# Latent attention: the last records of two query products on two halves of the array's rows, and their evictions a step later

## The chip, the cores and the metric

The program runs on one NeuronCore of a Trainium2 chip. The metric is the device time of one execution in microseconds (us). The engines are called PE (TensorE matmul), PEld (TensorE's weight loads, which run beside the matmuls), DVE (VectorE), ACT (ScalarE), POOL (GpSimd) and SP (the queue that issues most DMA transfers).

## The reference, cut to what matters

Two layers run over 1024 tokens of width 512. The change touches only the first of them, an attention over 32 heads whose queries are multiplied into a latent space of 64 dimensions; it needs 16 pairs of heads.

```python
c_q = hidden_states @ w_q_down                                   # 1024 x 192
q_nope = (c_q @ w_q_up_nope).reshape(b, s, H, DN)...             # H = 32, DN = 128
q_rope = (c_q @ w_q_up_rope).reshape(b, s, H, DR)...             # DR = 64
c_kv = hidden_states @ w_kv_down                                 # 1024 x 64
q_lat = einsum('bhsd,hdr->bhsr', q_nope, wuk)
scores = einsum(q_lat, c_kv) + einsum(rope(q_rope), rope(k_rope))
probs = softmax(causal(scores / sqrt(192)))
out_lat = einsum('bhst,btr->bhsr', probs, c_kv)
out = einsum('bhsr,hdr->bhsd', out_lat, wuv)
return out.reshape(b, s, H * DV) @ w_out
```

A rotary query of a pair of heads, and its latent query, are each a product of c_q (192 deep) with a weight of 128 columns. All such products are made precise by splitting both operands into a high part in a rounded fp32 type and a low part, and adding high x high, high x low and low x high.

## The kernel before, in words

The kernel has five stages; the change is in the second, `stage_mla` (line 237). `stage_latent` leaves c_q transposed in SBUF: the first 128 of its 192 rows as `cqa_h` and `cqa_l` (high and low), the last 64 rows twice, one copy above the other, so that 128 partitions are full: `cqb_hh` is high over high, `cqb_l` is low over low. The weight `wb_hl` has the high part of the 64 last weight rows in partitions 0 to 63 and the low part in 64 to 127. So the five matmuls of a query product are high x high, high x low, low x high for the 128 first rows, then `wb_hl` with `cqb_hh` (which is high x high plus low x high) and `wb_hl` with `cqb_l` (high x low, plus low x low, which is not needed).

`stage_mla` works in 16 rounds, one for each pair of heads (`steps`, a loop of two rounds with the first and the last written out). A round has 16 steps: step n scores one block of 128 tokens for one of the two heads (`score`, line 473), takes its row maximum (`row_max`, DVE), its exponentials (`exp`, ACT, line 661), and turns the probabilities of step n - 2 (`turn` on PE, line 497; the copies out of PSUM are `turned` on ACT and on DVE). The scores use two PSUM buffers (`sc0`, `sc1`), the turned probabilities two (`tb0`, `tb1`), and everything else shares two banks (`mb0`, `mb1`), which are counted by the semaphores `mb_read[0]` and `mb_read[1]`.

What else runs in a step, and in what order, is set by tables written out by hand: `WORK` for PE, `ACT_WORK`, `DVE_WORK`, `POOL_WORK` and `SP_WORK` (lines 284 to 296). On PE the work of a step stands behind its score and its turn, on ACT behind its exponential, on DVE behind its row maximum and copy. `OUT_BANK` and `BANK_OF` (lines 298 to 300) say which bank each piece of work uses. The pieces that matter here, for the pair that comes next, for this one and for the one before:

- `query` 0 to 3 (line 461): the four query products for the next pair, 512 columns each: two halves of the rotary query (0 and 1) at steps 5 and 6, two halves of the latent query (2 and 3) at steps 8 and 9, on banks 0, 1, 0, 1. ACT evicts a rotary half in one operation (line 640) and a latent half in two (lines 643, 644).
- `rope` : SP moves the rotary query across partitions with four DMAs for each half (line 417), and POOL rotates it with four operations for each half (lines 854 to 859). Then ACT rounds the two heads' queries (`split_query`, line 659, at steps 11 and 12) and POOL makes their low parts (line 865).
- `sums` 0 and `values` 0: the reciprocal sums are turned (line 515) and spread by eight DMAs (line 393); `values` 0 (line 517, matmuls at line 529) multiplies the first half of the probabilities with c_kv on bank 0, and DVE scales it (line 732). `split_out` (ACT, line 653) and `lower_out` (POOL, line 847) split the result.
- `out_weights` at step 11 (line 534, matmuls at 539): the pair's output weight on bank 1, rounded by ACT (line 648) and lowered by DVE (line 736).
- `out` 0 to 7 (line 542): the output products of the pair before, two of them at step 7 and two at step 10; DVE adds them to the tokens (line 740).

Of the kernel before, what the change touches and what calls it, by code (L numbers as in the profile page):

```python
# [17 lines left out]
F32R = mybir.dt.float32r  # L18
# [5 lines left out]
P = 128  # L24
S = 1024
# [3 lines left out]
BANK = 512  # L29
# [39 lines left out]
def from_one(eng, sem, value):  # L69

    if not (isinstance(value, int) and value <= 0):
        eng.wait_ge(sem, value)


def three(pe, out, terms, start=True, stop=True):

    for n, (l, r) in enumerate(terms):
        last = pe.matmul(out, l, r, start=start and n == 0, stop=stop and n == len(terms) - 1)  # L78
    return last
# [157 lines left out]
def stage_mla(nc, io, keep):  # L237

    with ExitStack() as ctx:
        al = Alloc(nc, ctx)  # L240
        pairs = keep.pairs
        nope, wuk, wuv, wout = pairs.nope, pairs.wuk, pairs.wuv, pairs.wout
        wa_f, wb_f, wq_in, wo_in = pairs.wa_f, pairs.wb_f, pairs.wq_in, pairs.wo_in
        wa_h, wa_l = al.sb("wa_h", [P, 2 * P], F32R), al.sb("wa_l", [P, 2 * P], F32R)
        wb_hl = al.sb("wb_hl", [P, 2 * P], F32R)
        q_f = [keep.late[:, 4 + e, :] for e in range(2)]
        r_f, r_sw = keep.late[:, 2, :], keep.late[:, 3, :]
        q_h = [[al.sb(f"q_h{u}{e}", [P, S], F32R) for e in range(2)] for u in range(2)]
# [12 lines left out]
        mb = [al.ps(f"mb{i}", [P, BANK]) for i in range(2)]  # L261
# [21 lines left out]

        WORK = {0: [("out", 0)], 1: [("out", 1), ("sums", 1)], 2: [("values", 1), ("latent", 0)],
                3: [("values", 2), ("out", 2)], 4: [("out", 3), ("values", 3)], 5: [("query", 0)], 6: [("query", 1)],
                7: [("out", 4), ("out", 5)], 8: [("query", 2)], 9: [("query", 3), ("sums", 0)], 10: [("out", 6), ("out", 7)],
                11: [("out_weights", 0)], 12: [("values", 0)]}
        ACT_WORK = {2: [("latent", 0)], 5: [("split_out", 1), ("query", 0)], 6: [("query", 1)], 8: [("query", 2)],
                    9: [("query", 3)], 11: [("split_query", 0), ("out_weights", 0)], 12: [("split_query", 1)],
                    13: [("split_out", 0)]}  # L290
        DVE_WORK = {0: [("invert", 1), ("out", 0)], 1: [("out", 1), ("sums", 1)], 3: [("out", 2)],
                    4: [("out", 3), ("values", 3)], 7: [("out", 4), ("out", 5)], 8: [("invert", 0)],
                    9: [("sums", 0)], 10: [("out", 6), ("out", 7)], 11: [("out_weights", 0)], 12: [("values", 0)]}
        POOL_WORK = [("lower_weights", 0), ("lower_out", 1), ("rope", 0), ("rope", 1),
                     ("split_query", 0), ("split_query", 1), ("lower_out", 0)]
        SP_WORK = [("sums", 1), ("load_q", 0), ("rope", 0), ("rope", 1), ("sums", 0), ("load_o", 0)]

        OUT_BANK = (0, 1, 0, 0, 0, 1, 0, 1)
        BANK_OF = {"sums": (0, 0), "latent": (0,), "out_weights": (1,), "out": OUT_BANK, "query": (0, 1, 0, 1),
                   "values": (0, 1, 1, 1)}  # L300

# [11 lines left out]
        def works(table, rnd, n):  # L313

            return [w for w in table.get(n, ()) if pair_of(*w) in kept(shape_of(rnd))]

        def reads(rnd, kind, k):

            b = BANK_OF[kind][k]
            same = lambda r: [w for n in range(NS) for w in works(WORK, r, n)  # L320
                              if BANK_OF[w[0]][w[1]] == b and w not in (("values", 1), ("values", 2))]
            if not isinstance(rnd, int):
                return rnd * len(same(1)) + (reads(1, kind, k) - len(same(1)))
            return sum(len(same(r)) for r in range(-1, rnd)) + same(rnd).index((kind, k)) + 1
# [57 lines left out]
        with nc.Block() as block:  # L382
# [63 lines left out]
            def _(pe):  # L446
                def bank_free(rnd, kind, k):

                    from_one(pe, mb_read[BANK_OF[kind][k]], reads(rnd, kind, k) - 1)
# [11 lines left out]
                def query(rnd, r, k):  # L461

                    t, h = QUERIES[k]
                    if k == 0:
                        pe.wait_ge(wsplit, 4 * r + 4)
                    bank_free(rnd, "query", k)
                    cols, half = slice(t * P, (t + 1) * P), slice(h * BANK, (h + 1) * BANK)
                    three(pe, mb[k % 2][:], [
                        (wa_h[:, cols], keep.cqa_h[:, half]), (wa_h[:, cols], keep.cqa_l[:, half]),
                        (wa_l[:, cols], keep.cqa_h[:, half]), (wb_hl[:, cols], keep.cqb_hh[:, half]),  # L470
                        (wb_hl[:, cols], keep.cqb_l[:, half])]).then_inc(qp, 1)

                def score(p, n, u):
                    i, e = n // 2, n % 2
# [67 lines left out]
                def out(rnd, p, j):  # L542
# [3 lines left out]
                    if j == 0:  # L546
                        pe.wait_ge(mb_read[1], reads(rnd - 1, "out_weights", 0))
                    bank_free(rnd, "out", j)
                    rows = slice(j * P, (j + 1) * P)
                    three(pe, mb[OUT_BANK[j]][:], [(ol_h[:, rows], wo_h[:]), (ol_h[:, rows], wo_l[:]),  # L550
                                             (ol_l[:, rows], wo_h[:])]).then_inc(op, 1)
# [69 lines left out]
            def _(act):  # L621
                def latent(rnd, r, k):
                    act.wait_ge(wlat_ps, r + 1)
                    act.wait_ge(wq_in, (r + 1) * (16 * NWQ))
                    for w, m, c, ok in ((wa_f, P, 0, wlat_ev), (wb_f, 64, P, mb_read[0])):
                        act.copy(w[:, 0:P], mb[0][0:m, c:c + P]).then_inc(ok, 1)

                    act.wait_ge(wlat_ev, r + 1)
                    act.wait_ge(mb_read[0], reads(rnd, "latent", 0))
                    from_one(act, qp, 4 * r)  # L630
                    act.copy(wa_h[:], wa_f[:]).then_inc(wsplit, 1)
                    act.copy(wb_hl[0:64, :], wb_f[:]).then_inc(wsplit, 1)

                def query(rnd, r, k):
# [44 lines left out]
                def run(rnd, n, u):  # L679
                    for kind, k in works(ACT_WORK, rnd, n):  # L680
                        if kind == "split_query":
                            split_query(rnd, rnd + 1, k, u)
                        else:
                            work[kind](rnd, rnd + pair_of(kind, k), k)
# [30 lines left out]
            def _(dve):  # L715
# [22 lines left out]
                def out(rnd, p, j):  # L738
                    dve.wait_ge(op, 8 * p + j + 1)
                    dve.tensor_tensor(keep.x[:, j, :], mb[OUT_BANK[j]][:], keep.x[:, j, :],  # L740
                                      ALU.add).then_inc(mb_read[OUT_BANK[j]], 1)

# [1542 lines left out]
def program(nc, io, out):  # L2285
    with ExitStack() as ctx:
# [13 lines left out]
        with ExitStack() as layer0:  # L2300
            a0 = Alloc(nc, layer0)
            keep.cos, keep.sin = keep.late[:, 0, :], keep.late[:, 1, :]
            keep.cqa_h, keep.cqa_l = a0.sb("cqa_h", [P, S], F32R), a0.sb("cqa_l", [P, S], F32R)
            keep.cqb_hh, keep.cqb_l = a0.sb("cqb_hh", [P, S], F32R), a0.sb("cqb_l", [P, S], F32R)
            keep.k_h, keep.k_l = a0.sb("k_h", [P, S], F32R), a0.sb("k_l", [P, S], F32R)
            keep.k2_h, keep.k2_l = a0.sb("k2_h", [P, S], F32R), a0.sb("k2_l", [P, S], F32R)
            keep.ckv = a0.sb("ckv", [P, ST, KVL])
            keep.x_in = a0.sem("a_x_in0")
            keep.pairs = PairWeights(a0, io)
            stage_latent(nc, io, keep)  # L2310
            stage_mla(nc, io, keep)
# [69 lines left out]
```

## Time and profile before

| | us |
|---|---|
| median of 3 runs | 1504.21 (1502.7 to 1506.7) |
| the profiled execution | 1504.59 |
| its span, first to last instruction | 1502.8 |
| PE busy | 1422.0 |
| DVE busy | 940.4 |
| ACT busy | 813.0 |
| POOL busy | 524.8 |

The page gives each engine's busy time, then forty slices of the span, the DMA queues, and groups of instructions by line with what released them. The trace behind it can be read as a timeline of one engine: the start of an instruction, its length, and in square brackets how long the engine stood idle before it and what ended that. A matmul's length is modelled and reaches into the next one; the distance between two starts is what it takes of PE's time. Shapes are partitions x elements; 128\*64 behind MATMUL is rows x columns of the weights.

### The profile page before, as it was taken

How to read it: one execution, taken by the hardware profiler on the slowest of the kernel's cores; microseconds unless marked ns; L12 is line 12 of the kernel's file. 1: busy time of each engine (PE TensorE's matmuls, PEld its weight loads, DVE VectorE, ACT ScalarE, POOL GpSimd, SP SyncE). 2: the span in 40 equal slices, each digit the busy share in tenths (PEclk: the TensorE clock that was granted, in tenths of full speed). 3: DMA queues.
4: the chain of work that ended last, by engine and by line, in shares of the span. 5: the costliest groups of instructions: out<-in, count | busy, mean ns of one | idle time of the engine just before them, and what ended most of it. 6: DMA issues, size and time to landing. Idle time of an engine off the chain costs nothing. (4 is left out here: it accounts for less than half of the span.)

```text
span 1502.8 us, 23934 instructions
## 1 busy us (share of the span) xinstructions
PE 1422.0 (95%) x8048; PEld 1011.7 (67%) x8048; DVE 940.4 (63%) x1530; ACT 813.0 (54%) x1730; POOL 524.8 (35%) x487
## 2 busy tenths in 40 slices
PE   5699999999999999999978998999999999999996
PEld 4567776776777776677656874555555558888885
DVE  4456655655665555566677647766666437777967
ACT  3566666666666565676543422565655665333433
POOL 0144454434445333444031144514041024444542
PEclk9799999999999999999989998999999999999999
DMA  5233344233334333333410044524335032000000
GB/s 183 75 44 45 46 52 53 33 51 39 42 48 53 38 47 48 43 40 41 88 57 1 1 57 71 84 32 71 45 59 121 14 131 108 1 0 1 7 22 28
DMA packets 61665, 75.90 MB, mean 51 GB/s; under 512 B 20640, under 2 KB 42144, under 8 KB 60704
## 3 DMA queue, kind: packets, MB, share of 16 engines
q1 hardware_dynamic: 57248, 64.55, 24.6%
q0 software_dynamic: 4352, 10.49, 4.9%
q8 instruction: 40, 0.66, 0.2%
q14 instruction: 25, 0.20, 0.0%
HBM read 42.49 MB, written 2.10 MB: 30 GB/s over the span
## 5 line engine op out<-in xcount | busy, mean ns | idle before, releaser
L1666 ACT ACTIVATE l_probs<-l_banks 128x512 f32<-128x512 f32 (+3 forms) x366 | 165.8, 495 | 137.1 <-PE l_banks L1610 91.4
L1706 DVE TENSOR_REDUCE pm<-l_sm 128x2 f32<-128x1024 f32 (+1 forms) x192 | 178.5, 956 | 93.2 <-PE l_sm L1580 60.8
L666 ACT ACTIVATE probs<-sc,nmax 128x128 f32<-128x128 f32 (+7 forms) x256 | 190.1, 743 | 72.3 <-DVE nmax L750 68.8
L750 DVE TENSOR_REDUCE nmax<-sc 128x1 f32<-128x128 f32 (+7 forms) x256 | 193.6, 756 | 32.4 <-PE sc L493 26.9
L674 ACT COPY pt<-tb 128x512 f32<-128x512 f32 (+3 forms) x256 | 129.4, 505 | 151.3 <-PE tb L507 150.3
L507 PE MATMUL tb<-ident,probs 128*128 128x128 f32 x1152 | 172.6, 275 | 2.0 <-ACT pt L674 1.1
L78 PE MATMUL sc<-k_h,q_h 128*128 128x512 f32 (+4 forms) x384 | 144.4, 376 | 10.4 <-DVE q_l L774 8.4
L507 PEld LDWEIGHTS tb<-ident,probs 128*128 128x128 f32 x1152 | 132.0, 141 | 13.5 <-DVE pt L758 3.8
L1607 PE MATMUL l_banks<-qk_bufs 128*128 128x512 f32 (+3 forms) x366 | 135.8, 413 | 2.4 <-DMA qk_bufs<-mT 2.0
L529 PE MATMUL mb<-pt,ckv 128*64 128x512 f32 (+2 forms) x736 | 131.7, 493 | 3.2 <-DVE x_tok L740 2.9
L78 PE MATMUL sc<-k_h,q_l 128*128 128x512 f32 (+4 forms) x384 | 132.4, 345 | 0.0
L78 PE MATMUL sc<-k_l,q_h 128*128 128x512 f32 (+4 forms) x384 | 132.3, 345 | 0.0
L1576 PE MATMUL l_sm<-qk_bufs 128*128 128x512 f32 (+3 forms) x384 | 114.0, 380 | 10.7 <-DVE pm L1706 7.1
L747 DVE TENSOR_TENSOR sc<-sc,mask 128x128 f32<-128x128 f32 x160 | 47.4, 296 | 121.6 <-PE sc L78 121.3
L1607 PEld LDWEIGHTS l_banks<-qk_bufs 128*128 128x128 f32 x366 | 68.7, 193 | 58.4 <-ACT l_probs L1666 34.8
L740 DVE TENSOR_TENSOR x_tok<-mb,x_tok 128x512 f32<-128x512 f32 x120 | 81.0, 686 | 36.7 <-PE mb L78 36.5
L78 PEld LDWEIGHTS sc<-k_h,q_h 128*128 128x128 f32 x384 | 72.7, 189 | 45.5 <-issue 17.7
L529 PEld LDWEIGHTS mb<-pt,ckv 128*64 128x64 f32 x736 | 47.6, 136 | 67.6 <-issue 57.0
L847 POOL TENSOR_TENSOR ol_l<-ol_f,ol_h 128x512 fp32r<-128x512 f32 x31 | 40.1, 1292 | 148.3 <-ACT ol_h L653 148.2
L2117 POOL TENSOR_TENSOR wall_l<-gated_late,wall_h 128x512 fp32r<-128x512 f32 x44 | 57.1, 1319 | 97.9 <-ACT wall_h L2023 97.9
L2176 DVE RECIPROCAL late<-late 128x512 f32<-128x512 f32 x27 | 90.5, 3352 | 0.8
L865 POOL TENSOR_TENSOR q_l<-late,q_h 128x1024 fp32r<-128x1024 f32 x30 | 71.3, 2377 | 46.9 <-ACT q_h L659 46.9
(289 smaller groups left out, 3094.4 us busy)
## 6 DMA issues: line engine op xcount, KB each, us to landing
gated_late<-in_gated SPq DMA_DIRECT2D x11, 768.0 KB, 13.4
wout<-in_w_out SPq DMA_DIRECT2D x16, 512.0 KB, 4.4
late<-late SPq DMA_DIRECT2D x128, 64.0 KB, 2.0
rb<-rT SPq DMA_DIRECT2D x248, 32.0 KB, 4.5
qk_bufs<-late SPq DMA_DIRECT2D x96, 64.0 KB, 5.0
qk_bufs<-late POOLq DMA_DIRECT2D x96, 64.0 KB, 5.6
nope_t<-in_nope_by_dim SPq DMA_DIRECT2D x16, 192.0 KB, 3.9
late<-in_gated SPq DMA_DIRECT2D x3, 768.0 KB, 7.8
```

Source lines behind the costliest of these rows:

```text
L78: last = pe.matmul(out, l, r, start=start and n == 0, stop=stop and n == len(terms) - 1)
L507: last = pe.transpose(tb[TB[g]][:, b, :], probs[n % 4][:, (j0 + b) * P:(j0 + b + 1) * P], keep.ident[:])
L529: last = pe.matmul(mb[g][64 * e:64 * e + 64, off:BANK], keep.ckv[:, j, :], pt[g][:, e, j, off:BANK], start=(j == 0), stop=(j == 4 * g + 3))
L666: act.activation(prob_row(n, s), score_row(n)[0], ACT.Exp, bias=nmax[:, s:s + 1], accum_out=ssum[:, n:n + 1]).then_inc(exped, 1)
L674: act.copy(pt[i // 4][:, e, j0:j0 + nb, (i % 4) * P:(i % 4 + 1) * P], tb[TB[g]][:, 0:nb, :]).then_inc(pt_act, 1)
L740: dve.tensor_tensor(keep.x[:, j, :], mb[OUT_BANK[j]][:], keep.x[:, j, :], ALU.add).then_inc(mb_read[OUT_BANK[j]], 1)
L750: dve.tensor_reduce(nmax[:, n % 4:n % 4 + 1], row, axes, ALU.max, negate=True).then_inc(negmax, 1)
L1576: last = pe.matmul(dst[:, par, 0:w], query_cols(b, s, i * P, P), keys(b, 2 * s + par)[:, c0:c0 + w], start=True, stop=not diagonal)
L1607: last = pe.matmul(dst[:, 0:w], keys(b, h)[:, j * P:(j + 1) * P], query_cols(b, h // 2, q0, w), start=True, stop=not diagonal)
L1666: act.activation(probs[(NC * g + c) % RING][:, h, 0:w], e_slot(g, n)[:, 0:w], ACT.Exp).then_inc(exped, 1)
L1706: dve.tensor_reduce(pm[g % 2][:, :, s, i, half], slot(("m", g, n))[:, :, 0:w], AX.X, ALU.max, negate=True).then_inc(freed, 1)
L2176: dve.reciprocal(den[:], den[:]).then_inc(rec_ok, 1)
```

## The change

The fifth matmul of the query products is made on half of the array's rows. Queries 0 and 2 stop after four matmuls; queries 1 and 3 are followed by two matmuls with 64 contracted rows each: rows 0 to 63 finish bank 0 with `wb_hl`'s high half, rows 64 to 127 finish bank 1 with `wb_again`, a second copy of that half which ACT writes into partitions 64 to 127. So bank 0 of each couple is complete only behind the second product, and ACT evicts both products of a couple at the step of the second one: 0 and 1 at step 6, 2 and 3 at step 9. `sums` 0 goes from step 9 to step 10, `values` 0 from step 12 to step 13, `split_out` 0 on ACT from 13 to 14, and `out` 6 and 7 swap their banks.

```diff
-        wb_hl = al.sb("wb_hl", [P, 2 * P], F32R)
+        wb_hl, wb_again = al.sb("wb_hl", [P, 2 * P], F32R), al.sb("wb_again", [P, 2 * P], F32R)
...
-                7: [("out", 4), ("out", 5)], 8: [("query", 2)], 9: [("query", 3), ("sums", 0)], 10: [("out", 6), ("out", 7)],
-                11: [("out_weights", 0)], 12: [("values", 0)]}
-        ACT_WORK = {2: [("latent", 0)], 5: [("split_out", 1), ("query", 0)], 6: [("query", 1)], 8: [("query", 2)],
-                    9: [("query", 3)], 11: [("split_query", 0), ("out_weights", 0)], 12: [("split_query", 1)],
-                    13: [("split_out", 0)]}
+                7: [("out", 4), ("out", 5)], 8: [("query", 2)], 9: [("query", 3)], 10: [("sums", 0), ("out", 6), ("out", 7)],
+                11: [("out_weights", 0)], 13: [("values", 0)]}
+        ACT_WORK = {2: [("latent", 0)], 5: [("split_out", 1)], 6: [("query", 0), ("query", 1)], 9: [("query", 2), ("query", 3)],
+                    11: [("split_query", 0), ("out_weights", 0)], 12: [("split_query", 1)], 14: [("split_out", 0)]}
...
-                    9: [("sums", 0)], 10: [("out", 6), ("out", 7)], 11: [("out_weights", 0)], 12: [("values", 0)]}
+                    10: [("sums", 0), ("out", 6), ("out", 7)], 11: [("out_weights", 0)], 13: [("values", 0)]}
...
-        OUT_BANK = (0, 1, 0, 0, 0, 1, 0, 1)
+        OUT_BANK = (0, 1, 0, 0, 0, 1, 1, 0)
...
-                        (wa_l[:, cols], keep.cqa_h[:, half]), (wb_hl[:, cols], keep.cqb_hh[:, half]),
-                        (wb_hl[:, cols], keep.cqb_l[:, half])]).then_inc(qp, 1)
+                        (wa_l[:, cols], keep.cqa_h[:, half]), (wb_hl[:, cols], keep.cqb_hh[:, half])], stop=False)
+                    if k % 2:
+                        first, second = slice(0, BANK), slice(BANK, S)
+                        pe.matmul(mb[0][:], wb_hl[0:64, cols], keep.cqb_l[0:64, first], start=False, stop=True).then_inc(qp, 1)
+                        pe.matmul(mb[1][:], wb_again[64:128, cols], keep.cqb_l[64:128, second], start=False, stop=True).then_inc(qp, 1)
...
                     act.copy(wa_h[:], wa_f[:]).then_inc(wsplit, 1)
+                    act.copy(wb_again[64:128, :], wb_f[:])
                     act.copy(wb_hl[0:64, :], wb_f[:]).then_inc(wsplit, 1)
```

From here on the lines of `stage_mla` behind the added ones stand two or three further down. On PE, what follows the second couple (the end of step 9, and step 10; `sc` are scores, `mb0<-ident,rinv` is `sums`, `wo_h,ol_h` an output product). Before:

```order
L78 MATMUL mb1<-cqb_hh,wb_hl 128x512
L78 MATMUL mb1<-cqb_l,wb_hl 128x512
L72 REGISTER_ALU
L515 MATMUL mb0<-ident,rinv 8x128
L72 REGISTER_ALU
L78 MATMUL sc0<-k_h,q_h10 128x512
```

With the change:

```order
L78 MATMUL sc0<-k_h,q_h10 128x512
L78 MATMUL sc0<-k_l,q_h10 128x512
L78 MATMUL sc0<-k_h,q_l10 128x512
L78 MATMUL sc0<-k_h,q_h10 128x256
L78 MATMUL sc0<-k_l,q_h10 128x256
L78 MATMUL sc0<-k_h,q_l10 128x256
L509 MATMUL tb0<-ident,probs0 128x128 x4
L509 MATMUL tb1<-ident,probs0 128x128
L72 REGISTER_ALU
L517 MATMUL mb0<-ident,rinv 8x128
L72 REGISTER_ALU
L78 MATMUL mb1<-wo_h,ol_h 128x512
```

The score of step 10 now follows the couple directly, `sums` stands behind that score and its turn, and the first output product of step 10 writes bank 1 (it wrote bank 0).

On ACT, steps 8 to 10 (`probs` are exponentials, `late<-mb` the evictions of the latent query, `pt<-tb` the copies of turned probabilities). Before:

```order
L643 ACTIVATE late<-mb0 64x512
L644 ACTIVATE late<-mb0 64x512
L673 REGISTER_ALU
L674 COPY pt0<-tb1 128x4x128
L662 REGISTER_ALU
L666 ACTIVATE probs1,ssum<-sc1,nmax0 128x640
L637 REGISTER_ALU
L643 ACTIVATE late<-mb1 64x512
L644 ACTIVATE late<-mb1 64x512
```

With the change:

```order
L677 COPY pt0<-tb1 128x4x128
L665 REGISTER_ALU
L669 ACTIVATE probs1,ssum<-sc1,nmax0 128x640
L640 REGISTER_ALU
L72 REGISTER_ALU
L646 ACTIVATE late<-mb0 64x512
L647 ACTIVATE late<-mb0 64x512
L640 REGISTER_ALU
L646 ACTIVATE late<-mb1 64x512
L647 ACTIVATE late<-mb1 64x512
```

All four evictions stand behind step 9's exponential; in the same way both rotary evictions stand behind step 6's.

On PE, steps 12 and 13 (`tb<-ident,probs` are turns, `mb0<-pt0,ckv` is `values` 0). Before:

```order
L507 MATMUL tb0<-ident,probs2 128x128 x4
L505 REGISTER_ALU
L507 MATMUL tb1<-ident,probs2 128x128 x2
L72 REGISTER_ALU
L529 MATMUL mb0<-pt0,ckv 64x512 x2
L529 MATMUL mb0<-pt0,ckv 64x384 x2
L529 MATMUL mb0<-pt0,ckv 64x256 x2
L529 MATMUL mb0<-pt0,ckv 64x128 x2
L72 REGISTER_ALU
L78 MATMUL sc1<-k2_h,q_h11 128x512
```

With the change:

```order
L509 MATMUL tb0<-ident,probs3 128x128 x4
L507 REGISTER_ALU
L509 MATMUL tb1<-ident,probs3 128x128 x2
L72 REGISTER_ALU
L531 MATMUL mb0<-pt0,ckv 64x512 x2
L531 MATMUL mb0<-pt0,ckv 64x384 x2
L531 MATMUL mb0<-pt0,ckv 64x256 x2
L531 MATMUL mb0<-pt0,ckv 64x128 x2
L72 REGISTER_ALU
L78 MATMUL sc0<-k_h,q_h10 128x512
```

`values` 0 stood between the turn of step 12 (`probs2`) and the score of step 13; it now stands behind the turn of step 13 (`probs3`).

## Rows read from the trace of the kernel before

**Rows 1.** The page, busy time of PE: us (share of span), instructions.

```profile
PE 1422.0 (95%) x8048; PEld 1011.7 (67%) x8048; DVE 940.4 (63%) x1530; ACT 813.0 (54%) x1730; POOL 524.8 (35%) x487
```

**Rows 2.** One round: length, busy us (instructions) of PE, PEld, DVE, ACT, POOL; PEclk, DMA.

```profile
316.30:360.50 44.20, 43.95 (x258) 31.66 (x256) 26.04 (x50) 28.13 (x65) 18.97 (x14) 1.00 0.37 45
```

**Rows 3.** PE's timeline: query 1's last matmul in two rounds, step 10's first output product.

```profile
287.75 0.39 PE L78 MATMUL mb<-cqb_l,wb_hl 128*128 128x512 f32 x1
287.98 0.40 PE L78 MATMUL sc<-k_h,q_h 128*128 128x512 f32 x1
...
296.97 0.48 PE L78 MATMUL mb<-wo_h,ol_h 128*128 128x512 f32 x1
...
331.93 0.39 PE L78 MATMUL mb<-cqb_l,wb_hl 128*128 128x512 f32 x1
```

**Rows 4.** Timeline of PE and PEld around the output weights (step 11).

```profile
299.49 0.71 PE L507 MATMUL tb<-ident,probs 128*128 128x128 f32 x5
300.13 1.08 PE L539 MATMUL mb<-wout,wuv 128*64 128x512 f32 x4
301.13 0.19 PEld L78 LDWEIGHTS sc<-k_h,q_h 128*128 128x128 f32 x1 [0.81 <-issue]
301.47 0.39 PE L78 MATMUL sc<-k_l,q_h 128*128 128x512 f32 x1
```

**Rows 5.** PE's timeline in the first stage: from 128 to 64 weight columns.

```profile
18.76 0.39 PE L78 MATMUL pj<-xT_h,wd_l 128*128 128x512 f32 x1
18.99 0.40 PE L78 MATMUL pj<-xT_h,wd_h 128*64 128x512 f32 x1
```

**Rows 6.** ACT's timeline: evictions (L640, L643), exponentials of steps 6 and 9, first rounding.

```profile
286.67 0.60 ACT L640 ACTIVATE late<-mb 128x512 f32<-128x512 f32 x1
287.75 0.69 ACT L666 ACTIVATE probs<-sc,nmax 128x512 f32<-128x512 f32 x1
288.43 0.59 ACT L640 ACTIVATE late<-mb 128x512 f32<-128x512 f32 x1
295.14 0.80 ACT L666 ACTIVATE probs<-sc,nmax 128x640 f32<-128x640 f32 x1
295.92 0.58 ACT L643 ACTIVATE late<-mb 64x512 f32<-64x512 f32 x1
301.98 1.05 ACT L659 CAST q_h<-late 128x1024 fp32r<-128x1024 f32 x1
```

**Rows 7.** Timeline of ACT and POOL: the split of the next pair's query weights.

```profile
321.50 0.40 ACT L632 CAST wb_hl<-wb_f 64x256 fp32r<-64x256 f32 x1
322.78 0.72 POOL L839 TENSOR_TENSOR wb_hl<-wb_f,wb_hl 64x256 fp32r<-64x256 f32 x1
```

**Rows 8.** Timeline of SP and POOL: rope's eight DMAs, first and last of eight operations.

```profile
287.29 5.00 SPq L417 DMA_DIRECT2D late<-late  x8
291.22 1.29 POOL L854 TENSOR_TENSOR late<-late 128x512 f32<-128x512 f32 x1 [3.08 <-DMA late<-late]
300.62 1.28 POOL L859 TENSOR_TENSOR late<-late 64x512 f32<-64x512 f32 x1
```

**Rows 9.** DVE's timeline: step 9's maximum, lowering of the output weight, step 12's copy.

```profile
294.28 0.82 DVE L750 TENSOR_REDUCE nmax<-sc 128x1 f32<-128x640 f32 x1
303.55 0.69 DVE L736 TENSOR_TENSOR wo_l<-mb,wo_h 128x512 fp32r<-128x512 f32 x1 [2.37 <-ACT wo_h L648]
305.15 0.41 DVE L758 COPY pt<-tb 128x256 f32<-128x256 f32 x1
```

**Rows 10.** PE's timeline: `values` 0, step 13's score and turn, step 14's score.

```profile
303.30 2.38 PE L529 MATMUL mb<-pt,ckv 128*64 128x512 f32 x16
305.60 0.50 PE L78 MATMUL sc<-k_h,q_h 128*128 128x512 f32 x1
307.01 0.82 PE L507 MATMUL tb<-ident,probs 128*128 128x128 f32 x6
307.59 0.48 PE L78 MATMUL sc<-k_h,q_h 128*128 128x512 f32 x1
```

## The prediction

> **What bounds the kernel now.** I read the page's busy times first: PE is at work for 1422.0 of 1502.8 us, 95% [rows 1]. A mean can hide stages, so next the table by stretches: in one round of the attention PE is busy for 43.95 of 44.20 us at the full granted clock (1.00, its 2.4 GHz level), while ACT, the next engine, is for 28.13 [rows 2]. A round takes 331.93 - 287.75 = 44.18 us [rows 3], and the timeline shows PE's starts following each other almost without a hole. So PE bounds a round, and the obvious reading of the change is that 32 matmuls leave it. But a busy PE in a fixed order only means that the others come in time. The question is how closely, and that I read from the timelines of ACT, DVE and POOL at the places that the change moves.
>
> Three things are just in time there. Step 10's first output product starts at 296.97 [rows 3], and step 9's evictions run from 295.92, a little over half a microsecond each [rows 6]. POOL's last rope operation ends at 300.62 + 1.28 = 301.90, and ACT's rounding of the query, which waits for it, starts at 301.98 [rows 8, 6]. DVE's copy of step 12, which frees the buffer for step 13's turn, ends at 305.15 + 0.41 = 305.56, and PE comes to that turn at 307.01, because `values` 0 has kept it busy from 303.30 to 305.60 [rows 9, 10].
>
> **The matmuls.** The fifth matmul of a query takes 287.98 - 287.75 = 0.23 us of PE [rows 3]. A round has four of them, 0.92; the change makes two couples, each of two half matmuls side by side. If a couple's end costs one such slot, PE is spared 2 x 0.23 = 0.46 a round, 7.4 in 16 rounds. No row shows matmuls on 64 of the rows, so I bound it. Nothing extra is the lower bound: going from 128 to 64 weight columns in the first stage, the next matmul starts 18.99 - 18.76 = 0.23 later, as always [rows 5]. The upper bound is the output weights, products of two column halves side by side [rows 4]: the five turns before them take (0.71 - 0.27) / 4 = 0.11 each if the last one lasts 0.27 like a single turn, so the next could start at 300.04 and starts at 300.13, 0.09 late; the weights of the score behind are loaded only at 301.13, with the score itself, whose second matmul follows after 0.34 in place of 0.23, another 0.11. With both on entry and on exit a switch costs 0.40, and a couple's end 0.63 against 0.46: PE loses 0.17 a couple. I take 0.40, because the output weights are a real pair side by side and the first stage's matmuls are not. The Trainium skill (TensorEngine Tiling (Array Packing), Key Properties) says that changing the tiling mode drains TensorE. By that rule PE alone would lose 32 x 0.17 = 5.4 us, without it it would gain 7.4; rows 4 bear it out and rows 5 do not.
>
> **Step 10's output product.** Step 9's exponential starts at 295.14, behind its maximum (294.28 + 0.82) [rows 6, 9]. With the first couple 0.17 later and query 2 without its fifth matmul, 0.23 earlier, it moves to 295.08. ACT then has four evictions where it had two, the other two having run a step before. The first starts 0.78 behind the exponential (295.92 - 295.14), and four take 4 x 0.59 = 2.36: they end at 298.22. The output product now writes bank 1, which is query 3's, the last one evicted, so with some 0.1 of signal it starts at 298.3, not at 296.97: **+1.35**. Without any switch cost it is 0.40 less, +0.95. Queued behind it on PE is all of step 11, so its score, its exponential and what ACT has behind that come 1.35 later: the rounding of the query from 301.98 to 303.33.
>
> **The rope.** Query 0 was evicted at 286.67, in step 5. Now it waits for step 6's exponential, which moves 0.23 earlier with PE and ended 288.43 - 287.75 = 0.68 behind its start: eviction at 288.20, **+1.53** [rows 6]. SP's DMAs start right behind it (286.67 + 0.60 to 287.29), POOL starts when they land, at 291.22, having waited 3.08, and has eight operations back to back up to 301.90 [rows 8]. Nothing in this chain has slack or gets shorter, so it ends at 303.43 and the rounding starts at 303.5. Two chains of different make meet at one place within 0.2; hence the delay there, +1.5, hardly depends on the price of the switch.
>
> **`values` 0.** On ACT the output weight is rounded behind that query; DVE's lowering waits for it (it already stands idle 2.37 for it), and behind that come step 12's maximum and copy [rows 9]. All moves by 1.5: the copy ends at 305.56 + 1.5 = 307.06. PE was to fill this time with `values` 0, but that now stands behind step 13's turn, whose last two blocks need the copy. They start at 307.1, take 0.22, then the switch 0.09 and `values` 0, 305.60 - 303.30 = 2.30 [rows 10], and step 14's score starts at 309.71 in place of 307.59: **+2.12 a round**. From there to the next round's step 5 PE works without slack, so the next round starts as much later.
>
> **Costs taken at nothing.** ACT's extra copy, 0.40 like its twin (321.50): the weights are complete at 323.50, and the queries run some 5 us later [rows 7, 3]. `sums` 0 a step later: its DMAs have the step that `values` 0 was given, and the next pair's output weights, behind them in SP's queue, are due a round later. `split_out` 0 a step later ends close to the next round's first output product; I leave it at 0 and in the range.
>
> **The sum.** Rounds 0 to 14 make queries: 15 x 2.12 = 31.8. Round 0 has no output products of a pair before it, so less to cover waits with: up to as much again, +2. The last round makes no queries and pays part of the later `values` 0 and its split, +1. Together about +35 on the profiled execution's own 1504.59 (0.4 above the median of 1504.21): **1540 us**. Bounds: with a free switch and the chains 0.3 shorter, 1.8 a round, 15 x 1.8 = 27 and nothing at the ends, 1532; with each chain 0.5 longer, 2.6 a round and 4 at the ends, 1548.
>
> **The rivals.**
> - *The two halves run one after the other* (the change does not do what it says). Each couple costs 0.23 more; step 10's output product comes 0.23 later still, which then leads the rope: some 15 x 0.2 = 3 on top, 1543. For it: no row shows row halves; against it: the column halves do run in pairs [rows 4]. 0.12; time alone cannot tell it from my forecast, the trace can.
> - *Only the bank wait counts*: the rope has slack elsewhere and the turn of step 13 is not held up, so that a round gains 1.35: 15 x 1.35 = 20, 1525. Against it, 301.90 and 301.98 lie too close [rows 6, 8]. 0.11.
> - *PE alone counts, and each switch costs 0.40*: 1504.6 + 5.4 = 1510. It needs the evictions in time. 0.04. This is how the skill's rule would decide.
> - *PE alone counts and the switch is free* (the other side): 32 x 0.23 = 7.4 less, 1497. It decides if ACT is done with the four evictions when PE comes to the output product, which from 295.9 to 297.0 leaves under 0.28 for each; they take 0.59 [rows 6]. 0.05.
>
> **How the numbers follow.** My forecast has 0.68, its size between 1532 and 1548. The range takes in the serial halves and the bank wait alone, 1523 to 1550; the two PE cases, 0.09, and some error of size stay outside. A measurement of this kernel tells about 0.3%, 4.5 us, from no change. Faster by more: most of the last rival, 0.04. Within: the rest of it and half of the third, 0.03. Slower: 0.93.
>
> **What would show it.** In the changed profile: the two half matmuls starting within a few hundredths of each other (or 0.23 apart, for the serial rival); their weight loads not ahead of them; PE idle about 1 us before step 10's first output product, with ACT's eviction as its releaser; POOL's first rope operation waiting longer, some 4.6 in place of 3.08; PE idle before the turn of step 13 on DVE's copy; a round of 46.3 in place of 44.18. If rounds are shorter than 44, or ACT's second rounding does not come later, the argument is wrong; if the round is near 45.5, only the bank wait was right.

## The result

| | before | with the change |
|---|---|---|
| median of 4 runs, us | 1504.22 (1502.7 to 1506.7) | 1548.12 (1544.15 to 1548.63) |
| the profiled execution, us | 1504.59 | 1548.34 |
| its span, us | 1502.8 | 1546.5 |

The changed kernel is slower by a ratio of 1.0288, 95% interval 1.0276 to 1.0301: 43.9 us. The forecast was 1540 in a range of 1523 to 1550.

### The profile page after: what moved, and what is told of

It is laid out like the page before. It is cut to its first block and busy times, and to the rows that moved or that the text cites. A ratio compares the mean times of both kernels' runs of the same rounds, so it can differ in the third digit from the quotient of the medians.

```text
span 1546.5 us, 23950 instructions
## 1 busy us (share of the span) xinstructions
PE 1437.7 (93%) x8048; PEld 1005.3 (65%) x8048; DVE 941.5 (61%) x1530; ACT 822.1 (53%) x1746; POOL 524.1 (34%) x487
## 5 line engine op out<-in xcount | busy, mean ns | idle before, releaser
L1610 PEld LDWEIGHTS l_banks<-qk_bufs 128*128 128x128 f32 x366 | 68.7, 193 | 58.3 <-ACT l_probs L1669 34.8
```

Source lines behind the costliest of these rows:

```text
L1610: last = pe.matmul(dst[:, 0:w], keys(b, h)[:, j * P:(j + 1) * P], query_cols(b, h // 2, q0, w), start=True, stop=not diagonal)
```

## The profile after

The page's busy times, which answer to [rows 1]:

```profile
PE 1437.7 (93%) x8048; PEld 1005.3 (65%) x8048; DVE 941.5 (61%) x1530; ACT 822.1 (53%) x1746; POOL 524.1 (34%) x487
```

PE's share is lower, and its busy time is 15.7 us longer, although its 32 couples end in half matmuls. Now the round. The split of the next query weights is a mark that comes once a round on ACT; a line's own view gives its first and its last start, before and after:

```profile
L631 ACT CAST wa_h<-wa_f x16: 404/404/406, 39.0 to 674.6; 128x256 fp32r<-128x256 f32 x16
```

```profile
L633 ACT CAST wa_h<-wa_f x16: 404/404/406, 38.7 to 715.3; 128x256 fp32r<-128x256 f32 x16
```

The 15 intervals between them were 635.6 us and are 676.6: 41.0 of the 43.7 us lie there. One by one, from ACT's timeline: the first (the prologue's end and the begin of round 0) 22.71 before, 25.25 after; round 0 38.56 and 45.26; the 13 others 44.18 each and 46.62 in the median (46.55 to 46.69). To set the round of [rows 3] beside one of the changed kernel, take 18.70 off the times of the latter (its split stands at 295.71, that of before at 277.01). PE's timeline of that round; the first couple's end is the two rows that read `cqb_l`, the second stands the same at 313.86:

```profile
305.99 0.40 PE L78 MATMUL mb<-cqb_hh,wb_hl 128*128 128x512 f32 x1
306.31 0.50 PE L472 MATMUL mb<-cqb_l,wb_hl 64*128 64x512 f32 x1
306.32 0.49 PE L473 MATMUL mb<-cqb_l,wb_again 64*128 64x512 f32 x1
306.75 0.50 PE L78 MATMUL sc<-k_h,q_h 128*128 128x512 f32 x1
307.08 0.40 PE L78 MATMUL sc<-k_l,q_h 128*128 128x512 f32 x1
...
317.03 0.50 PE L78 MATMUL mb<-wo_h,ol_h 128*128 128x512 f32 x1 [0.76 <-ACT late L647]
...
325.86 0.44 PE L509 MATMUL tb<-ident,probs 128*128 128x128 f32 x2 [0.68 <-DVE pt L761]
326.23 2.37 PE L531 MATMUL mb<-pt,ckv 128*64 128x512 f32 x16
328.54 0.50 PE L78 MATMUL sc<-k_h,q_h 128*128 128x512 f32 x1
...
333.91 1.06 PE L509 MATMUL tb<-ident,probs 128*128 128x128 f32 x8 [0.29 <-ACT pt L677]
```

There are three holes: before step 10's output product, before the last blocks of step 13's turn (neither was there in [rows 3, 10]), and a small one before the turn of step 14's probabilities, which PE makes at step 0 of the next round. Who makes them late is read on the three other engines. ACT, where L643 evicts the rotary query, L646 and L647 the latent one:

```profile
306.93 1.09 ACT L643 ACTIVATE late<-mb 128x512 f32<-128x512 f32 x2
...
313.79 0.79 ACT L669 ACTIVATE probs<-sc,nmax 128x640 f32<-128x640 f32 x1 [0.17 <-DVE nmax L753]
...
316.39 0.59 ACT L647 ACTIVATE late<-mb 64x512 f32<-64x512 f32 x1
...
321.90 0.19 ACT L669 ACTIVATION_READ_ACCUMULATOR probs<-sc,nmax 128x1 f32 x1
322.22 1.05 ACT L662 CAST q_h<-late 128x1024 fp32r<-128x1024 f32 x1
...
332.67 0.61 ACT L656 CAST ol_h<-ol_f 128x512 fp32r<-128x512 f32 x1
333.18 0.58 ACT L677 COPY pt<-tb 128x512 f32<-128x512 f32 x1
```

POOL's first and last rope operation, and DVE's copy of step 12:

```profile
311.49 1.30 POOL L857 TENSOR_TENSOR late<-late 128x512 f32<-128x512 f32 x1 [4.65 <-DMA late<-late]
...
320.86 1.28 POOL L862 TENSOR_TENSOR late<-late 64x512 f32<-64x512 f32 x1
```

```profile
325.39 0.41 DVE L761 COPY pt<-tb 128x256 f32<-128x256 f32 x1
```

In the times of before: the exponential of step 9 starts at 295.09, the last latent eviction ends at 298.28, the rotary one starts at 288.23, the query's rounding at 303.52, the copy ends at 307.10. In [rows 6, 9] the exponential was at 295.14, the rotary eviction at 286.67, the rounding at 301.98, the copy's end at 305.56, and POOL's wait in [rows 8] 3.08 where it is 4.65. The rounding of the query starts at 322.22 behind two things that end within 0.05 of each other: ACT's exponential of step 11 (321.90 + 0.19 = 322.09), which the wait at step 10 has made late, and POOL's last rope operation (320.86 + 1.28 = 322.14).

## The experiments

My theory was the one on record: step 10's bank, the rope behind the late rotary eviction, and the late `values` 0 make the loss; PE's own account of the halves is small. Its rivals here: the row halves themselves cost the time, or one of the three moves alone. All times of one kernel are set against runs of the kernel before on the same chip. The round is the median of the 13 intervals of its profile, of which before has 44.18.

| kernel | median us | ratio (95%) | prologue | round 0 | round |
|---|---|---|---|---|---|
| with the change | 1548.12 | 1.0288 (1.0276 to 1.0301) | 25.25 | 45.26 | 46.62 |
| order alone | 1548.90 | 1.0289 (1.0272 to 1.0306) | 22.71 | 44.86 | 46.84 |
| half matmuls alone | 1526.35 | 1.0150 (1.0133 to 1.0167) | 23.01 | 38.95 | 45.65 |
| late rotary eviction alone | 1520.36 | 1.0111 (1.0094 to 1.0128) | 22.70 | 41.48 | 44.95 |
| late latent eviction alone | 1529.01 | 1.0172 (1.0155 to 1.0189) | 22.71 | 40.34 | 45.65 |
| late `values` 0 alone | 1529.11 | 1.0179 (1.0162 to 1.0196) | 22.72 | 41.70 | 45.74 |
| change, `values` 0 back | 1537.23 | 1.0219 (1.0202 to 1.0236) | 25.25 | 40.83 | 46.15 |
| change, `out` 6 and 7 a step later | 1550.59 | 1.0310 (1.0290 to 1.0330) | 25.25 | 45.05 | 46.62 |
| change, PE kept at work in round 0 | 1548.11 | 1.0302 (1.0285 to 1.0319) | 25.26 | 42.57 | 46.63 |
| before, PE kept at work in the prologue | 1505.67 | 1.0017 (1.0008 to 1.0026) | 21.56 | 38.87 | 44.18 |

**The order without the halves.** The change with this undone, and without ACT's extra copy:

```diff
-                        (wa_l[:, cols], keep.cqa_h[:, half]), (wb_hl[:, cols], keep.cqb_hh[:, half])], stop=False)
-                    if k % 2:
...
+                        (wa_l[:, cols], keep.cqa_h[:, half]), (wb_hl[:, cols], keep.cqb_hh[:, half]),
+                        (wb_hl[:, cols], keep.cqb_l[:, half])]).then_inc(qp, 1)
```

> The change's order, tables and banks, but every query keeps its fifth full matmul and no half matmul is made. Theory (the late evictions and the late `values` 0 cost the time, the halves do not): PE has no switch, so a couple is 0.17 cheaper than with the change, but the round hangs on ACT, POOL and DVE: POOL's last rope operation, and with it the query's rounding, stays 1.5 later than before, and a round stays at 46.3 to 46.6. Time 1543 to 1549, within 0.3% of the change's 1548. Rival 'the row halves cost the time': the order alone is free, 1504 to 1508. Rival 'half and half' (each switch counts in full besides): 1548 - 32 x 0.17 = 1542 or less.

1548.90, the whole loss: the new order makes it, without the halves and without the second copy of the weights. The round is even 0.22 longer than with them; with a full fifth matmul in query 2, the wait at step 10 is 0.95 in place of 0.76:

```profile
315.28 0.50 PE L78 MATMUL mb<-wo_h,ol_h 128*128 128x512 f32 x1 [0.95 <-ACT late L643]
```

What the halves so save in a round, 13 x 0.22 = 2.9 us, they lose in the prologue, which with full matmuls is 22.71 as before.

**The half matmuls without the order.** Before, with the fifth matmul of every query on 64 rows:

```diff
-                        (wa_l[:, cols], keep.cqa_h[:, half]), (wb_hl[:, cols], keep.cqb_hh[:, half]),
-                        (wb_hl[:, cols], keep.cqb_l[:, half])]).then_inc(qp, 1)
+                        (wa_l[:, cols], keep.cqa_h[:, half]), (wb_hl[:, cols], keep.cqb_hh[:, half])], stop=False)
+                    pe.matmul(mb[k % 2][:], wb_hl[0:64, cols], keep.cqb_l[0:64, half], start=False, stop=True).then_inc(qp, 1)
```

> The order of the kernel before; the fifth matmul of every query runs on rows 0 to 63 alone, with the same 512 columns (it leaves out only low x low, as the change does). So PE makes no fewer slots, and goes four times a round to half rows and back. Theory (a switch there and back costs 0.40, drain and bare weight load): the stretch from the fourth matmul to the next product's start is 0.40 longer, 64 x 0.40 = 25.6 in all, PE being the bound: about 1528, 1518 to 1532 where waits swallow a part. Rival 'the switch is free, what the couple pays is something else': 1504 to 1506. Rival 'only the drain, the weight load hides': 64 x 0.09 to 0.11 x 2 = 6 to 14, 1510 to 1518.

1526.35. PE's timeline around one of them:

```profile
291.43 0.40 PE L78 MATMUL mb<-cqb_hh,wb_hl 128*128 128x512 f32 x1
291.76 0.49 PE L471 MATMUL mb<-cqb_l,wb_hl 64*128 64x512 f32 x1
292.18 0.50 PE L78 MATMUL sc<-k_h,q_h 128*128 128x512 f32 x1
292.51 0.39 PE L78 MATMUL sc<-k_l,q_h 128*128 128x512 f32 x1
```

From the fourth matmul to the score's second are 1.08 us; at 0.23 for each of three steps it would be 0.69. So there and back costs 0.39, on PE, with nothing else late. Three of four in a round cost that, and the one that `sums` follows, 0.29: 1.46, and the round is 1.47 longer. This is the price that the forecast took from the output weights, 0.40 [rows 4]. The Trainium skill (TensorEngine Tiling (Array Packing), Key Properties) says that a change of the tiling mode drains TensorE, and this run agrees, with 0.39 us for there and back. How much of it is the drain, and how much that the half's weights are loaded only together with its matmul (at 291.75; elsewhere in this chain a load starts with the matmul before), is not told apart. That a step from 128 to 64 weight columns cost nothing [rows 5] says nothing about half the rows.

**Each move alone.** Three kernels with full matmuls; first the rotary eviction:

```diff
-        ACT_WORK = {2: [("latent", 0)], 5: [("split_out", 1), ("query", 0)], 6: [("query", 1)], 8: [("query", 2)],
+        ACT_WORK = {2: [("latent", 0)], 5: [("split_out", 1)], 6: [("query", 0), ("query", 1)], 8: [("query", 2)],
```

> The kernel before with one thing moved: ACT evicts query 0 at step 6, behind that step's exponential, together with query 1. No half matmuls, everything else unchanged. Theory: the four DMAs and POOL's rope start 1.5 to 1.8 later, the query's rounding too, and the exponential and the copies of step 12 behind it; but `values` 0 still stands at step 12 and hides most of it: a round of 44.3 to 44.8, time 1506 to 1516. Rival 'the rope sets the round': the whole delay counts, 15 x 1.5 = 23, 1524 to 1530. Rival 'the rope has slack': 1503 to 1506.

1520.36, above the forecast, below 'the rope sets the round'. The rounding came 1.71 later, as said. I had taken `values` 0 as cover for what is behind it and looked at DVE's copy alone. On ACT the exponential of step 12 stands behind the rounding too, and step 14's score waits for it, as PE's weight loads show:

```profile
313.06 0.19 PEld L78 LDWEIGHTS sc<-k_h,q_h 128*128 128x128 f32 x1 [0.34 <-ACT probs L666]
```

That score comes 0.54 late and the next 0.74. Of this 0.15 was there already at step 7: the output product on query 0's bank starts 0.40 behind its turn, where it was 0.25, since that bank is read later too. So the rope has two ways to hold up PE; with `values` 0 closing the first, the second makes some 0.6 of the 0.77 that a round loses here. Then the latent eviction:

```diff
-... 8: [("query", 2)],
-                    9: [("query", 3)], 11: ...
+... 9: [("query", 2), ("query", 3)], 11: ...
-        OUT_BANK = (0, 1, 0, 0, 0, 1, 0, 1)
+        OUT_BANK = (0, 1, 0, 0, 0, 1, 1, 0)
```

and `sums` 0 from step 9 to 10.

> The kernel before (full matmuls) with the second couple alone treated as in the change: query 2 evicted at ACT's step 9 with query 3, `sums` 0 at step 10, banks of `out` 6 and 7 swapped; the rope and `values` 0 as before. Theory: step 10's first output product waits for ACT's four evictions, 1.4 to 1.6 us, and nothing else is late, so a round is longer by just that: 45.6 to 45.8, time 1525 to 1530. Rival 'the four evictions are covered': 1503 to 1506. Rival 'this alone is the change's loss': 1545 to 1550.

1529.01 and a round of 45.65. The output product waits for the evictions, and the wait stays in the round whole:

```profile
306.66 0.50 PE L78 MATMUL mb<-wo_h,ol_h 128*128 128x512 f32 x1 [0.94 <-ACT late L643]
```

The third kernel has `sums` 0 at step 10, `values` 0 at 13, `split_out` 0 at 14, and the banks swapped, with all evictions of queries where they were:

> The kernel before (full matmuls, all evictions of queries at their old steps) with `sums` 0 at step 10, `values` 0 at step 13, `split_out` 0 at step 14 and the banks of `out` 6 and 7 swapped. Theory: PE reaches step 13's turn 2.3 us earlier, 304.71 in the time of the round shown of before, and waits for DVE's copy that ends at 305.56, so 0.85 a round, up to 1.3 with what ACT's later `split_out` adds: 45.0 to 45.5, and 2 to 4 more in round 0, where that idle time comes with the lower clock: 1518 to 1528. Rival 'a late `values` 0 costs only together with the late rope': 1504 to 1508. Rival 'it costs all the 2.3 us that it took to cover': 1538 to 1543.

1529.11, round 45.74: above the 45.0 to 45.5 that I gave. The wait for DVE is there, 0.44 by the record,

```profile
315.90 0.44 PE L507 MATMUL tb<-ident,probs 128*128 128x128 f32 x2 [0.44 <-DVE pt L758]
```

but something ahead of it was missing from my account. With the banks swapped, step 10's second output product stands on the bank of `sums` 0, one piece behind it, and waits until DVE has read that:

```profile
308.00 0.50 PE L78 MATMUL mb<-wo_h,ol_h 128*128 128x512 f32 x1 [0.19 <-DVE rT L724]
```

That makes step 11 some 0.6 late, DVE's copy too, and step 14's score 1.30 late where I had 0.85. In the change this wait hides behind that for the evictions. The rest comes at the turn of step 14's probabilities, where PE waits 0.28 for ACT.

The three moves alone cost 0.77, 1.47 and 1.56 a round, together 3.80; in the change they cost 2.44, and with full matmuls 2.66. They are no terms to be added: the last two kernels have the later `sums` 0 and the swapped banks in common, and the rope and the bank wait reach the same turn and the same exponential.

**One part of the change undone.** First `values` 0:

```diff
-                11: [("out_weights", 0)], 13: [("values", 0)]}
+                11: [("out_weights", 0)], 12: [("values", 0)]}
...
-                    11: [("split_query", 0), ("out_weights", 0)], 12: [("split_query", 1)], 14: [("split_out", 0)]}
+                    11: [("split_query", 0), ("out_weights", 0)], 12: [("split_query", 1)], 13: [("split_out", 0)]}
```

> The change with one part undone: `values` 0 on PE and DVE goes back to step 12, `split_out` 0 to step 13 (`sums` 0 stays at step 10, halves, evictions and banks stay). Theory: `values` 0 again covers 2.3 us of PE's wait for DVE's copy, so only the wait for ACT's four evictions at step 10 (1.35) and the two switches (0.34) are left: a round of 45.6 to 45.9, some 0.75 less than the change's 46.63; time 1533 to 1540. In round 0, where PE stood idle for 2.69 us before that turn and its clock fell to 0.50, the wait should be about gone and the clock stay at 1.00. Rival 'the late values 0 costs nothing by itself': 1546 to 1549. Rival 'it is all of the loss': 1504 to 1512.

1537.23, as expected in total and not in its make. The round falls by 0.47 only, to 46.15; the wait for DVE's copy is gone, but the exponential of step 12 has taken its place, as with the late rope alone, and the wait of 0.76 at step 10 is as it was:

```profile
323.89 0.50 PE L78 MATMUL sc<-k_h,q_h 128*128 128x512 f32 x1 [0.25 <-ACT probs L669]
```

Round 0 falls by 4.43. Then the bank wait:

```diff
-... 10: [("sums", 0), ("out", 6), ("out", 7)],
-                11: [("out_weights", 0)], ...
+... 10: [("sums", 0)],
+                11: [("out", 6), ("out", 7), ("out_weights", 0)], ...
```

> The change with the two output products of step 10 (`out` 6 and 7) moved to step 11, ahead of the output weights, on PE and DVE; all else as changed. So PE does not stand waiting for ACT's evictions at step 10. Theory (two chains of different make meet at step 13's turn: without the one the rope still holds it): the wait at step 10 goes, the one at step 13 grows by about as much: round 46.0 to 46.6, time 1538 to 1548. Rival 'the bank wait is the loss, the rest follows from it': the round falls by 1.35, time 1525 to 1530.

1550.59: no gain, and a round of 46.62, that of the change to the hundredth (one of the 13 took 49.38; of that below). The hole at step 10 is gone; one of 0.41 has come before step 11's turn, for ACT's copy behind the evictions, and the one before step 13's turn is 0.84 where it was 0.68. Ahead of the rounding ACT now stands idle 2.33 for POOL, where in the change it was 0.13 (322.09 to 322.22):

```profile
328.19 0.44 PE L509 MATMUL tb<-ident,probs 128*128 128x128 f32 x2 [0.84 <-DVE pt L761]
```

```profile
324.55 1.05 ACT L662 CAST q_h<-late 128x1024 fp32r<-128x1024 f32 x1 [2.33 <-POOL late L862]
```

Of two chains that end at one place, taking one away gains nothing: without the bank wait the rope alone holds the round where it was. The reverse, the new order with the rotary query evicted early, was not run.

**Round 0 and the clock.** Round 0 and the prologue lose 9.2 us, a fifth of the whole. PE's timeline of the changed kernel's round 0 at the same turn, and the table by stretches (length, busy us of PE, PEld, DVE, ACT, POOL, then PEclk, DMA share, GB/s):

```profile
88.64 1.08 PE L509 MATMUL tb<-ident,probs 128*128 128x128 f32 x4 [2.69 <-ACT pt L677]
90.12 0.69 PE L509 MATMUL tb<-ident,probs 128*128 128x128 f32 x2 [0.39 <-DVE pt L761]
90.74 4.54 PE L531 MATMUL mb<-pt,ckv 128*64 128x512 f32 x16
```

```profile
86.00:88.00 2.00, 0.00 (x0) 0.00 (x0) 0.00 (x0) 1.51 (x3) 0.73 (x2) 1.00 0.72 46
88.00:90.00 2.00, 1.08 (x4) 0.71 (x4) 1.95 (x4) 0.73 (x3) 2.00 (x1) 0.66 0.75 79
90.00:92.00 2.00, 1.88 (x6) 0.82 (x8) 1.39 (x3) 2.00 (x4) 0.08 (x2) 0.50 0.70 247
```

PE has no output products in this round, comes to the turn early and waits 2.69 us. Behind that the granted clock is 0.50, the level of 1.2 GHz, and `values` 0, which takes 2.37 at 1.00, takes 4.54. To see whether the idle time does it, ten matmuls that nobody reads were put into that hole:

```diff
+                        if isinstance(rnd, int) and rnd == 0 and n == 13:
+                            bank_free(0, "values", 0)
+                            for _ in range(10):
+                                pe.matmul(mb[0][:], keep.cqa_h[:, 0:P], keep.cqa_h[:, 0:BANK], start=True, stop=True)
```

> The change, with ten matmuls of 128x512 more in round 0 alone, between the score of step 13 and its turn, into `mb0`, which nothing uses there (`values` 0 writes over them); the outputs are as before. They fill 10 x 0.23 = 2.3 of the 2.69 us for which PE stood idle there. Theory (the idle time lets the clock fall, and that is what makes `values` 0 take 4.54 in place of 2.3): granted clock 1.00 from 88 to 96, `values` 0 in 2.3, round 0 43.0 in place of 45.26, all other rounds the same: time 2 us less, 1545 to 1547, hardly to be told in the total. Rival 'the slow `values` 0 has another cause' (its data or PSUM): 4.5 stays, and round 0 stays 45.3.

```profile
85.25 2.56 PE L567 MATMUL mb<-cqa_h 128*128 128x512 f32 x10
88.15 0.63 PE L509 MATMUL tb<-ident,probs 128*128 128x128 f32 x4 [0.34 <-ACT pt L681]
...
90.00 2.37 PE L531 MATMUL mb<-pt,ckv 128*64 128x512 f32 x16
```

The clock stays at 1.00, `values` 0 takes 2.37, round 0 is 42.57. So the slow `values` 0 comes from the idle time; that is one profile of each kernel, but the two others with such a hole (2.87 us with the order alone, 2.69 with `out` 6 and 7 a step later) are at 0.50 behind it too. The total, though, is 1548.11, the same as without the ten matmuls and above the 1545 to 1547 that I expected: in its profile one later round takes 47.35, and 2.36 us come back behind the last split, some 1.5 of it in a stretch in the last round (below).

The same was tried on the kernel before, where PE stands idle for 2.91 and for 8.44 us around the first queries:

```diff
+                        if n == 5:
+                            fill(6)
                         run(-1, n)
+                    fill(34)
+
+                def fill(count):
+                    for _ in range(count):
+                        pe.matmul(tb[0][:, 0:4, :], keep.cqa_h[:, 0:P], keep.cqa_h[:, 0:BANK], start=True, stop=True)
```

> The kernel before, with 40 matmuls of 128x512 more ahead of round 0, whose results nobody reads: 6 before the first query product, into the 2.91 us for which PE waits there, and 34 behind the last, into the 8.44 us before round 0's first score; the outputs are as before. Theory (PE's idle time lets the clock fall, and round 0 begins at 0.50): 34 x 0.23 = 7.8 us fit in the idle time; the clock is at 1.00 from about 43 on; from round 0's first score at 56.3 to 65, work of 8.6 us at the low level takes less, by 2 to 4 us as far as the exponentials allow, and the queries 1 less: time 1498 to 1502, and all later rounds 44.18. Rival 'round 0's start hangs on ACT and DVE': 1503 to 1506 at the same granted clock of 1.00. Rival 'the matmuls are at the low clock themselves and come in the way': 34 x 0.43 = 14.6, 6 us too long: 1508 to 1512.

1505.67, 1.0017 (1.0008 to 1.0026): a miss, and very slightly slower rather than faster. By stretches:

```profile
41.00:46.00 5.00, 4.93 (x22) 4.05 (x22) 0.00 (x0) 2.34 (x4) 0.04 (x1) 1.00 0.46 123
...
56.00:58.00 2.00, 1.45 (x13) 1.21 (x11) 1.09 (x3) 0.81 (x4) 0.00 (x0) 1.00 0.00 0
58.00:60.00 2.00, 2.00 (x10) 1.53 (x9) 0.72 (x2) 1.17 (x7) 0.00 (x0) 0.51 0.00 0
```

The queries run at 1.00 (0.60 from 41 to 46 in before), and the first interval is 1.15 shorter. But PE's waits of 1.96 and 0.49 us around the first scores remain, behind them the clock is down at 58, and the start of round 0 runs at the low level after all; behind the last split 1.4 us more are lost. What makes the whole slightly slower stays open. No kernel of this study beats the one before.

## Why the prediction was right, and where it was off

*The order makes the loss, not the halves.* Shown: order alone costs the same 1.0289 as the whole. With the order of before, the half matmuls cost 1.0150 by themselves; behind the waits of the new order their price is hidden, and a round is 0.22 shorter with them.

*The halves run side by side.* They start 0.01 apart (306.31, 306.32); the serial rival is out. *A couple's end costs 0.63 against 0.46:* from the fourth matmul to the score's second are 1.09 us; with the two plain fifth matmuls of before it would be 4 x 0.23 = 0.92. 0.17 more, as forecast, and 0.39 for a switch in a kernel of its own. The two PE rivals, 1510 and 1497, needed evictions in time.

*The chain of step 10:* output product forecast for 298.3, is at 298.33. The exponential ahead of it 295.08, is 295.09. *The rope:* eviction 288.20, is 288.23; POOL's wait 4.6, is 4.65; rounding 303.5, is 303.52. *`values` 0:* copy's end 307.06, is 307.10; the turn's last blocks 307.1, are at 307.16; step 14's score 309.71, is at 309.84. So the delay there is 2.25 in place of 2.12.

*The sum* is where it was off: 43.7 us on the span, and the forecast's terms make 31.8 + 3 = 34.8. The forecast's own bounds were 1532 to 1548, and 1548.12 stands at the upper one. That it fits is in part luck: the bound stood for 2.6 a round and 4 at the ends, and measured are 2.44 a round and some 7 at the ends. Three terms were too small.

- **A cost taken at nothing: `split_out` 0 a step later.** On ACT it now stands ahead of the copy that the turn of step 14's probabilities waits for (332.67, 333.18), PE's third hole. Every kernel here with `split_out` at step 14 has a wait of 0.28 to 0.30 there in every second round and 0.17 to 0.21 in the others, those with it at step 13 one of 0.05 to 0.08 and at most 0.01. They are the same kernels that have `values` 0 at step 13; the two were not tried apart. With that and the 0.13 above a round pays 2.44, not 2.12: 13 x 0.32 = 4.2 us.
- **Round 0: forecast 2.12 + 2, measured 6.70.** The reason given, less work as cover, was right; the size missed what the idle time does to the clock, 4.54 - 2.37 = 2.2 us. The kernel with PE kept at work shows that part: 2.69 less, which leaves 4.01 of the 4.12 forecast.
- **The prologue: forecast 0, measured 2.54.** Round 0's first score waits for the rope of the first pair, which DVE makes, and the rope for the first rotary eviction. Before:

```profile
43.92 0.60 ACT L640 ACTIVATE late<-mb 128x512 f32<-128x512 f32 x1 [4.19 <-PE mb L78]
48.42 0.69 DVE L765 TENSOR_TENSOR late<-late 128x512 f32<-128x512 f32 x1 [12.37 <-DMA late<-late]
```

With the change:

```profile
41.58 0.79 PE L78 MATMUL mb<-cqa_h,wa_h 128*128 128x512 f32 x1 [3.45 <-POOL wb_hl L842]
46.12 1.09 ACT L643 ACTIVATE late<-mb 128x512 f32<-128x512 f32 x2 [6.19 <-PE mb L473]
50.63 0.69 DVE L768 TENSOR_TENSOR late<-late 128x512 f32<-128x512 f32 x1 [14.91 <-DMA late<-late]
```

Counted from the split (at 39.01 and 38.68), the eviction was at 4.91 and is at 7.44, 2.53 later, and the rope 2.54 later. 0.53 of it is ACT's extra copy, a cost taken at nothing: that the queries run 5 us behind the weights holds in the rounds, but here the first query waits for them, 3.45 us where it was 2.91. The other 2.00 come because query 0 is complete only behind the second product. Both belong to the halves: the order alone, without them, leaves the prologue at 22.71. The third query waits 0.69 for ACT as well, and the rest run at 0.50 until 51 where they ran at 1.00 from 45 on, but that does not count here: the latent evictions end at 53.69, the rope at 55.99.

What was forecast for the last rounds, 2.12 + 1, is 3.06 (831.22 - 828.16 behind the last split). So close a fit is luck: the three other kernels with the new order and `values` 0 at step 13 have 832.22 to 833.58 there.

*What the working did not see:* had `values` 0 not moved, the rope would have held PE by another way, the exponential of step 12 (some 0.6 of the 0.77 a round with the late rope alone). And the rival that counts the bank wait alone was put at 1525; alone it makes 1529, in the change it ends together with the rope, and taking it away gains nothing.

## What to carry to other kernels

Here a busy engine in a fixed order was at 95% only because others came just in time; before moving an eviction a step, follow it to the next two places where the bound engine waits, on every engine behind it, and see whether chains meet there. Chains that meet don't add, and undoing one may give nothing back: the bank wait here gave 0, the late `values` 0 gave 0.47 of 2.44 a round. A slot saved on the array was worth less than the switch there and back: here a couple saves 0.23 and pays 0.40; several couples behind one switch were not tried.

## What the runs showed of the hardware

Half the array's rows with no partner cost 0.39 for the switch; for the output weights' column halves the forecast had estimated 0.40 from [rows 4].

The clock's fall behind short waits is not the same from run to run. In the last round PE waits 1.23 us for ACT before a score (at 770.65 with the change, at 768.58 with PE kept at work in round 0) and then 0.56 before an output product. The changed kernel's profile, and that of the other:

```profile
772.51 0.50 PE L78 MATMUL mb<-wo_h,ol_h 128*128 128x512 f32 x1 [0.56 <-POOL ol_l L850]
```

```profile
772.00:774.00 2.00, 1.49 (x7) 1.24 (x7) 1.17 (x2) 1.31 (x5) 0.45 (x1) 1.00 0.92 389
```

```profile
770.44 0.72 PE L78 MATMUL mb<-wo_h,ol_h 128*128 128x512 f32 x1 [0.57 <-POOL ol_l L854]
```

```profile
770.00:772.00 2.00, 1.56 (x4) 1.27 (x5) 0.61 (x1) 1.25 (x5) 0.39 (x1) 0.64 0.90 377
772.00:774.00 2.00, 2.00 (x8) 1.71 (x7) 1.35 (x2) 0.00 (x0) 0.00 (x0) 0.51 0.17 66
```

The same waits, and the clock stays at 1.00 in the one and falls to 0.51 in the other, some 1.5 us of loss. The interval of 49.38 in the kernel with `out` 6 and 7 a step later shows what that can add: there the rope's DMAs kept POOL waiting 1.08 longer than the 4.65 of the changed kernel's round, and behind the turn the clock is at 0.50:

```profile
172.24 1.29 POOL L857 TENSOR_TENSOR late<-late 128x512 f32<-128x512 f32 x1 [5.73 <-DMA late<-late]
```

```profile
188.00:190.00 2.00, 2.00 (x8) 0.65 (x6) 0.00 (x0) 1.73 (x4) 1.68 (x1) 0.50 0.13 49
```

1.08 late in a transfer goes with 49.38 - 46.62 = 2.76 there. In the kernel with PE kept at work in round 0 the same transfer is 0.71 late in the same round, the clock stays at 1.00, and the round takes 47.35, 0.72 more:

```profile
169.24 1.28 POOL L861 TENSOR_TENSOR late<-late 128x512 f32<-128x512 f32 x1 [5.36 <-DMA late<-late]
```

So one execution of this kernel can't be read to 2 us, and a hole that is filled may come back elsewhere.
